# Moving half of the weight splitting from the first graph stage into the expert stage

### What is the reference?

```python
x = x + _L0_gnn_ref(_layernorm(x), adj, W1, b1, ...)      # first and second graph stage
x = x + _L0_ffn_ref(_layernorm(x), Wg, bg, W1, b1, W2, b2) # gate stage, expert stage
x = x + _L1_gnn_ref(_layernorm(x), adj, Wg0, bg0, Wg1, bg1, Wih, Whh, bih, bhh)  # third graph, LSTMs
x = x + _L1_ffn_ref(_layernorm(x), ...)

def _L0_ffn_ref(x, Wg, bg, W1, b1, W2, b2):
    topk_scores, topk_idx = jax.lax.top_k(jnp.einsum('bsd,ed->bse', x, Wg) + bg, 2)
    ...
    for e in range(8):
        h = jax.nn.relu(jnp.einsum('bsd,hd->bsh', x, W1[e]) + b1[e])
        y = jnp.einsum('bsh,dh->bsd', h, W2[e]) + b2[e]
        out = out + combine[..., e:e + 1] * y
```

### Which lines change?

In the first graph stage only the experts' weights are split, in the same 16 turns, in pieces half as wide (128 x 512). Pieces 8 to 15 (adjacency, LSTM, graph weights) keep their width and are loaded, split and stored in the expert stage: one every fourth tile, with the cast on ScalarE and the subtraction on VectorE, and load and store issued by SyncE. The values in `split_parts` are the same.

```diff
--- before.py
+++ after.py
@@ -30,6 +30,7 @@
 FULL = TOK // S
 NT = (2 * TOK + E * (N - 1)) // N
 PIECE = 2 * FH
+HALF = FH
 ADJ, LSTM, GRAPH = E, E + 2, E + 6
 EPS = 1e-5
 BIG = 3.0e38
@@ -276,8 +277,8 @@
         gL = sb("gL", [P, 2, N], F32R)
         normed, xh, xl = sem("normed"), sem("xh"), sem("xl")
         agg, gh, gl, y, yev, sts = (sem(n) for n in ("agg", "gh", "gl", "y", "yev", "sts"))
-        raw = sb("raw", [P, 2, PIECE])
-        parts = sb("parts", [P, 2, 2, PIECE], F32R)
+        raw = sb("raw", [P, 2, HALF])
+        parts = sb("parts", [P, 2, 2, HALF], F32R)
         whi, wlo = sem("weights_high"), sem("weights_low")
         win = [sem(f"weights_in{u}") for u in range(2)]
         wout = [sem(f"weights_out{u}") for u in range(2)]
@@ -285,8 +286,8 @@
 
         def keep(sp, t):
             sp.wait_ge(wlo, t + 1)
-            sp.dma_start(split[t], parts[:, t % 2].rearrange("p y n -> p (y n)").bitcast(F32))\
-                .then_inc(wout[t % 2], 16)
+            sp.dma_start(split[t // 2].rearrange("p (y n) -> p y n", y=2)[:, :, t % 2 * HALF:(t % 2 + 1) * HALF],
+                         parts[:, t % 2].bitcast(F32)).then_inc(wout[t % 2], 16)
 
         @block.sync
         def _(sp):
@@ -295,7 +296,7 @@
             for t in range(B):
                 if t >= 2:
                     sp.wait_ge(wlo, t - 1)
-                sp.dma_start(raw[:, t % 2, :], d["tosplit"][:, t * PIECE:(t + 1) * PIECE]).then_inc(win[t % 2], 16)
+                sp.dma_start(raw[:, t % 2, :], d["tosplit"][:, t * HALF:(t + 1) * HALF]).then_inc(win[t % 2], 16)
                 if t:
                     keep(sp, t - 1)
             keep(sp, B - 1)
@@ -810,6 +811,11 @@
         hH, hL = sb("hH", [P, R, N], F32R), sb("hL", [P, R, N], F32R)
         yf = sb("yf", [P, 2, N])
         yt = sb("yt", [P, 2, K, P])
+        raw = sb("raw", [P, 2, PIECE])
+        parts = sb("parts", [P, 2, 2, PIECE], F32R)
+        rin = [sem(f"piece_in{r}") for r in range(2)]
+        rout = [sem(f"piece_out{r}") for r in range(2)]
+        rhi, rlo = sem("piece_high"), sem("piece_low")
         win = [sem(f"weights{r}") for r in range(WR)]
         bin_ = [sem(f"biases{r}") for r in range(WR)]
         xin = [sem(f"x_in{r}") for r in range(XR)]
@@ -835,6 +841,15 @@
             for j in range(WR):
                 load(j)
             for j in range(NT):
+                if j % 4 == 0 and 0 <= j // 4 - 2 < B - E:
+                    r = j // 4 - 2
+                    sp.wait_ge(rlo, r + 1)
+                    sp.dma_start(split[E + r], parts[:, r % 2].rearrange("p y n -> p (y n)").bitcast(F32))\
+                        .then_inc(rout[r % 2], 16)
+                if j % 4 == 0 and 0 <= j // 4 - 1 < B - E:
+                    r = j // 4 - 1
+                    sp.dma_start(raw[:, r % 2, :], d["tosplit"][:, (E + r) * PIECE:(E + r + 1) * PIECE])\
+                        .then_inc(rin[r % 2], 16)
                 if j + WR < NT:
                     sp.wait_ge(m2, (j + 1) * FJ)
                     sp.wait_ge(yfd, j + 1)
@@ -844,6 +859,7 @@
             keep(NT - 1)
             for r in range(2):
                 sp.wait_ge(yout[r], 16 * len(range(r, NT, 2)))
+                sp.wait_ge(rout[r], 16 * len(range(r, B - E, 2)))
 
         @block.gpsimd
         def _(pool):
@@ -902,6 +918,12 @@
                     act.wait_ge(yout[j % 2], 16 * (j // 2))
                 act.activation(yt[:, j % 2].rearrange("p k n -> p (k n)"), ps[7][:, :], ACT.Copy).then_inc(yev, 1)
 
+            def piece_high(r):
+                act.wait_ge(rin[r % 2], 16 * (r // 2 + 1))
+                if r >= 2:
+                    act.wait_ge(rout[r % 2], 16 * (r // 2))
+                act.activation(parts[:, r % 2, 0, :], raw[:, r % 2, :], ACT.Copy).then_inc(rhi, 1)
+
             x_high(0)
             hidden(0)
             hidden(1)
@@ -913,6 +935,8 @@
                 hidden(c + 3)
                 if j:
                     y_rows(j - 1)
+                if j % 4 == 2 and 0 <= j // 4 - 1 < B - E:
+                    piece_high(j // 4 - 1)
                 if j + 1 < NT:
                     hidden(c + 4)
                     hidden(c + 5)
@@ -946,6 +970,11 @@
                     dve.wait_ge(ytd, j - 1)
                 dve.tensor_scalar(yf[:, j % 2, :], ps[4 + j % 2][:, :], bias[:, j % WR, FJ:FJ + 1], None,
                                   ALU.add).then_inc(yfd, 1)
+
+            def piece_low(r):
+                dve.wait_ge(rhi, r + 1)
+                dve.tensor_tensor(parts[:, r % 2, 1, :], raw[:, r % 2, :], parts[:, r % 2, 0, :].bitcast(F32),
+                                  ALU.subtract).then_inc(rlo, 1)
 
             x_low(0)
             low(0)
@@ -961,6 +990,8 @@
                 if j + 1 < NT:
                     low(c + 4)
                     low(c + 5)
+                if j % 4 == 2 and 0 <= j // 4 - 1 < B - E:
+                    piece_low(j // 4 - 1)
             y_sum(NT - 1)
 
         @block.tensor
```

### What does the profiler show before the change?

How to read it: one execution, slowest core, us unless ns; L and a number is a source line. 1 busy time by engine, 2 the same in 40 slices (tenths; PEclk the granted TensorE clock), 3 DMA queues, 4 the chain that set the end, 5 groups by cost and what they waited for, 6 DMA issues and landing times. The chain is left out here.

```text
span 1370.0 us, 17683 instructions
## 1 busy us (share of the span) xinstructions
PE 1011.3 (74%) x4475; PEld 785.5 (57%) x4475; DVE 981.9 (72%) x2645; ACT 822.6 (60%) x1537; POOL 536.8 (39%) x529
## 2 busy tenths in 40 slices
PE   1784758575989999670687888988899935388851
PEld 1563447423878888550576776677887824255631
DVE  7565868895656666352677766877887877499978
ACT  3684857301878888461344447877787746277754
POOL 1354710004757777507777700111222113244424
PEclk9998965555999999885788999999999955599975
DMA  4596012103879888944232200000000000122102
GB/s 194 173 318 245 0 31 63 31 1 96 248 194 248 252 238 256 167 98 117 81 110 81 52 7 1 1 0 1 1 1 1 0 3 1 37 79 77 54 34 92
DMA packets 70099, 126.18 MB, mean 92 GB/s; under 512 B 14512, under 2 KB 51904, under 8 KB 62208
## 3 DMA queue, kind: packets, MB, share of 16 engines
q0 software_dynamic: 17008, 66.08, 17.8%
q1 hardware_dynamic: 53008, 59.14, 13.2%
HBM read 89.80 MB, written 35.39 MB: 91 GB/s over the span
## 5 line engine op out<-in xcount | busy, mean ns | idle before, releaser
L863 POOL DMA_INDIRECT e_xt<-token_rows,slot_token x156 | 159.7, 1024 | 188.9 <-POOLq L90 141.7
L939 DVE TENSOR_TENSOR e_hL<-e_hf,e_hH 128x512 fp32r<-128x512 f32 x156 | 107.9, 692 | 107.5 <-ACT e_hH L897 105.9
L1414 ACT ACTIVATE g_gates<-bank,lb 128x512 f32<-128x512 f32 (+1 forms) x252 | 141.5, 645 | 60.6 <-PE bank L260 56.4
L1390 POOL CAST g_xsL<-HL 128x512 fp32r<-128x512 f32 (+1 forms) x56 | 49.0, 878 | 242.2 <-PE bank L260 175.7
L1089 POOL DMA_INDIRECT f_y<-slot_rows,pos x128 | 124.1, 969 | 39.0 <-issue 39.0
L893 ACT ACTIVATE e_hf<-bank,e_bias 128x512 f32<-128x512 f32 x156 | 107.7, 690 | 20.5 <-PE bank L260 8.0
L258 PE MATMUL bank<-g_xsH,lwL 128*128 128x512 f32 (+1 forms) x204 | 75.4, 370 | 19.4 <-ACT g_xsH L1423 16.4
L1762 POOL TENSOR_TENSOR i_wL<-i_raw,i_wH 128x512 fp32r<-128x512 f32 x32 | 52.7, 1647 | 78.0 <-DVE i_wH L1803 44.3
L897 ACT ACTIVATE e_hH<-bank,e_bias 128x512 fp32r<-128x512 f32 x117 | 80.0, 684 | 0.0
L258 PE MATMUL bank<-e_hH,e_w 128*128 128x512 f32 x156 | 62.9, 403 | 16.7 <-DVE e_hL L939 16.5
L259 PE MATMUL bank<-g_xsL,lwH 128*128 128x512 f32 (+1 forms) x204 | 73.7, 361 | 0.0
(11 more groups left out here) (355 smaller groups left out, 3310.1 us busy)
## 6 DMA issues: line engine op xcount, KB each, us to landing
e_w<-split_parts POOLq DMA_DIRECT2D x39, 1024.0 KB, 5.9
split_parts<-b_parts SPq DMA_DIRECT2D x16, 1024.0 KB, 5.0
slot_rows<-e_yt SPq DMA_DIRECT2D x39, 256.0 KB, 4.4
b_raw<-in_tosplit SPq DMA_DIRECT2D x16, 512.0 KB, 5.9
i_raw<-in_hw SPq DMA_DIRECT2D x64, 128.0 KB, 2.1
XT<-in_x_tm SPq DMA_DIRECT2D x4, 1024.0 KB, 7.9
token_rows<-d_xt SPq DMA_DIRECT2D x16, 256.0 KB, 2.3
out_x<-j_o SPq DMA_DIRECT2D x16, 256.0 KB, 2.0
```

Source lines behind the costliest of these rows:

```text
L863: pool.indirect_dma_start(out=xt[:, j % XR, k, :], out_offset=None, in_=xs, in_offset=bass.IndirectOffsetOnAxis(ap=res.slot_token[:, c:c + ...
L939: dve.tensor_tensor(hL[:, c % R, :], hf[:, c % 2, :], hH[:, c % R, :].bitcast(F32), ALU.subtract).then_inc(lod, 1)
L1390: pool.tensor_copy(w.shaped(xsL[:, v % XR, 0:w.n]), w.tokens(res.HL, g, c, s).bitcast(F32))\
L1414: ins = act.activation(gates[:, k % GR, gate, 0:w.n], ps[4 * u + gate][:, 0:w.n], ACT.Tanh if gate == 2 else ACT.Sigmoid, bias=res.lb[:, o ...
```

### How long did it take before?

| | |
|---|---|
| median of the timed runs | 1372.48 us |
| the profiled execution: own time, span | 1371.64 us, 1370.0 us |
| PE busy over the span | 1011.3 us (74%) |
| DVE busy | 981.9 us (72%) |
| ACT busy | 822.6 us (60%) |
| POOL busy | 536.8 us (39%) |
| granted TensorE clock over the span | 0.839 |
| first graph stage, 42 to 131 us: PE, ACT, DVE busy | 71.04, 59.88, 51.81 us of 89 |
| expert stage's DVE subtraction L939, 128x512 | 692 ns each, x156 |
| expert stage's ACT high part L897, 128x512 | 684 ns each, x117 |
| expert stage's weight load, 1 MB | 5.9 us median to landing, x39 |
| first graph stage's load and store of a piece | 5.9 and 5.0 us median to landing, x16 each |

### Faster or slower?

Change in run time: +0.47%.

| | before | after |
|---|---|---|
| timed runs, median (range) | 1369.61 us (1364.36 to 1376.76), 20 runs | 1376.11 us (1368.21 to 1387.06), 20 runs |
| ratio after/before | | 1.0047, interval 1.0026 to 1.0068 |
| the profiled execution: own time, span | 1371.64, 1370.0 us | 1384.42, 1382.8 us |
| first graph stage ends (the first c_mv) | 131.08 us | 126.31 us |
| first and last output tile of the expert stage | 347.69, 614.77 us | 342.19, 624.87 us |

The change costs 0.47%, about 6.5 us. It sits in two stages: 4.8 us are won in the first graph stage (12 were forecast), and in this trace 15.6 are lost in the expert stage.

What follows compares the result with a forecast made beforehand. It took the two-buffer split ring to pace the first graph stage and TensorE to be nearly always busy in the expert stage. 12 us saved less 7 given back made 5 faster, 1367 us, range 1357 to 1378.

Steps and rivals of the forecast that it cites:

- 12 were forecast: First graph stage: 8.5 us saved over 15 turns and 3.5 at the stage's end, together 12.
- prediction of 5 us faster: Whole kernel: 12 us saved, 7 given back, 1367 us; chance 0.47 of faster by over 0.5%.
- 12 us won against 7 given back: First graph stage saves 12 us; expert stage loses 4 for the passes and 3 for the traffic.
- What paced the first graph stage before: First graph stage: a two-buffer ring sets the pace, 9.73 us for two turns; TensorE waits for b_xL behind the cast.
- A turn falls to about 4.3 us and 15 turns save 8.5: First graph stage: halved pieces drop the ring to about 3 us, a turn to about 4.3, saving about 8.5.
- The stage's end gives back 3.5 us: First graph stage's end: next stage starts ten us after the last matmul began; halved pieces should give back 3.5.
- 0.5 us a piece, 4 in all: Expert stage: eight full pieces' passes on ScalarE and VectorE charged 0.5 us each, 4 in all.
- ScalarE's idle share: Expert stage: a pass of about 1.1 us on ScalarE against about 1 us of slack per 6.4 us tile.
- one chain, hidden value to matmul: Expert stage: a 1.2 us VectorE pass against about 0.8 us between a hidden value's low part and its matmul.
- 3 us for the traffic: Expert stage: 12 MB moved lifts 240 GB/s to 300; a store and load meet padding tiles near 550-590 us; charged 3.
- The rival with saturated DMA engines: Expert stage: 40 us of DMA work against 35 idle, gathers delayed, longer padding stall, 20 us lost, 1380; slower given 0.17.

### Why the prediction of 5 us faster was wrong

The kernel became 0.47% slower, 1376.1 against 1369.6 us, inside the stated range of 1357 to 1378 but with the change in the other direction. The main cause is the added half of the change, the eight pieces of weights that are loaded, split and stored in the expert stage. It costs 0.99% when it is put alone into the kernel before (1387.7 us against 1373.6 on the same chip, interval 0.68 to 1.30%), about 14 us. The removed half, halved pieces in the first graph stage, gives back 4.8 us in the traces (the next stage starts at 126.3 instead of 131.1). That makes 9 where 6.5 were measured, within the intervals. The prediction had 12 us won against 7 given back: both sums failed, by about 7 us each. In what follows the expert stage's 39 tiles are counted by their outputs, 6.40 us apart when nothing is in the way, and a starved tile is one in which an engine waits for a DMA; the longest such wait is at tile 33. Point by point:

- **What paced the first graph stage before: right.** A ring of two buffers, load, cast, subtraction and next load, took 9.7 us for two turns, and TensorE waited for the low part of x, which stood behind the cast. With half pieces no cast waits for its load in the steady turns, and the ring no longer sets the pace.
- **"A turn falls to about 4.3 us and 15 turns save 8.5": wrong, and this is the first step that failed.** The turn went from 4.95 to 4.89 us, and the last matmul started 1.4 us earlier. A new limit took the ring's place: VectorE's subtraction of two SBUF operands, the low part of x, took 1.55 us instead of 0.69, starting 0.29 us into GpSimd's subtraction of the piece and ending 0.55 after it. Before, the cast was held up by its load and the low part of x followed it at once, 0.16 us ahead of GpSimd's start; with the load early, the cast ran first, then came a wait of 0.37 us for the high part of x, and GpSimd got in between. The prediction had no term for the two engines' overlap. With the cast moved behind the low part of x, and nothing else changed, it took 0.69 us again, a turn 4.41 us, the stage ended at 116.5 instead of 126.3, and the kernel took 1370.3 us (ratio to before 0.9994, interval 0.9966 to 1.0022). The Trainium skill, "SBUF — State Buffer", section "Who interferes with whom", says that a VectorE instruction with two SBUF inputs contends with a GpSimd instruction that reads SBUF, and that issue order decides who blocks. These traces agree, with 1.55 us where GpSimd's starts first and 0.69 where VectorE's does.
- **"The stage's end gives back 3.5 us": right.** From the start of the last matmul of the first graph stage to the next stage it is 7.0 us instead of 10.4.
- **"0.5 us a piece, 4 in all" for the passes in the expert stage: half of what the steady tiles show.** The durations of the cast and the subtraction were right (1.05 us on ScalarE, 1.22 on VectorE), the slack was not. The tile with the pass takes 7.23 us instead of 6.40 and the next one 6.64: 1.07 a piece, 7.5 for the seven outside the starved tiles. Of it, 0.60 is TensorE waiting to turn y, because VectorE's sum of y stands behind the 1.22 us subtraction. This wait was 5.0 us, in eight times, with the passes alone, and 0.8 us, once, with the loads and stores alone, as in the kernel before. The prediction had compared the passes with ScalarE's idle share and with one chain, hidden value to matmul, and had not followed the output y, the next thing VectorE does after the subtraction. In time, though, the passes alone cost 1.8 us (interval -1.9 to 5.3), and the 4 us charged lie inside that.
- **"3 us for the traffic": too low, but only in company.** The loads and stores alone cost 0.27% (interval 0.01 to 0.52), 3.7 us, and the passes alone 0.13% (interval of -0.14 to 0.39), 1.8 us; together they cost 0.99%. **Adding the two terms up, 4 and 3, is the second step that failed:** the sum of 7 is near the 5.5 that the two cost one at a time, and together they cost 14. The traces show two places. Ahead of each pass, the piece's load and store delay an earlier store of output rows, ScalarE waits for it, and the cast stands right behind: tiles 17 and 21 took 7.30 and 7.22 us with both and 6.40 with the passes alone. With the traffic alone such a delay was made good in the next tiles; with a pass there it was not. Over the tiles 14 to 24 that is 4.9 us of excess with both, against 3.3 for the passes and -0.8 for the traffic. The larger place is the starved tiles. ScalarE's waits for stores of output rows, over the whole stage, were 15.0 us with the passes alone, 30.2 with the traffic alone, 36.2 with both, and 25.2 and 22.1 in two traces of the kernel before. With passes alone tile 33 took 19.7 us, with both 31.0, and in the two traces of the kernel before 26.1 and 27.4. A reading that fits, inferred and not shown by itself: a slower TensorE lets the DMA engines run ahead and so repays part of its delay in the starved tiles, unless their spare time is filled, here with 12 MB more. With a piece every third tile, so that no load or store of a piece falls near tile 33, that tile took 21.0 us, but tiles 19, 20 and 25 were long in that trace, and the time stayed 0.61% over before. So this one other placement gained nothing; others were not tried.
- **The rival with saturated DMA engines, which lost 20 us in the expert stage for 1380 us**, named the right stage and a loss nearer to the measured 14 than the forecast's 7, but its mechanism held only in part. The gathers were not delayed: from 340 us to the end of the stage TensorE waited 4.0 us for tokens, against 5.8 before; it was the stores of output rows that landed late. From 342 to 548 us the engines' mean share went from 0.83 to 0.89, at 278 GB/s. For 20 us of that it was 0.99 at 319 GB/s and TensorE stayed busy, and with the traffic alone the tiles 19 to 24 held 6.40 us. The longer last stall that it named is there, 30.5 against 26.1 and 27.4 us at tile 33.

A second run bears out the 14 us. With the cast moved, the first graph stage ended 14.6 us earlier than in the kernel before, and the whole kernel was level with it.

What stays open is the split of the 14 us between the tiles of the pieces and the starved tiles, and what makes the stores land so late in the latter. The two traces of the kernel before differ by 3.8 us in this stage with nothing changed, and the profiled execution of the changed kernel was 8 us above its median.

### What carries over to other kernels?

When a late load is made early, look at what it had kept in order: the wait had placed VectorE's two-input subtraction ahead of GpSimd's, and a one-line change of order (the release of GpSimd's work behind the critical subtraction) was worth 0.5% of the time, more than the 4.8 us that halving the pieces had won without it. When passes are added to an engine with "idle time", follow the instruction queued right behind each one to the engine that waits for it; a pass of 1.2 us cost 0.6 on TensorE through a sum that had looked incidental. Two additions that each cost little may use the same spare time; measure them together: here 0.13% and 0.27% apart, 0.99% together.

### What did the runs show of the hardware beyond that?

- A VectorE subtraction with one operand in PSUM (the low part of the aggregated features, in the first graph stage) kept its 0.68 to 0.69 us where GpSimd's subtraction ran over it: in the kernel before it starts at 74.77, inside GpSimd's 74.33 to 77.12. The one with both operands in SBUF (the low part of x), started inside GpSimd's, took 1.54 to 1.61 us with GpSimd's of 1.28 to 1.29, and 2.11 once in the kernel before, with GpSimd's of 2.40. Where VectorE's started first it kept 0.69 us and GpSimd's was the longer one: 2.77 to 2.79 us in the steady turns before, against 2.34 and 2.38 in the last two, which no such subtraction meets.
- In the stalls the DMA engines are busy and move little: in the kernel before, from 555 to 590 us, a share of 0.93 at 142 GB/s, where the steady tiles have 0.83 at 240. What fills the engines' time there was not found. The length of such a stretch moves from run to run with nothing changed: 11.95 and 8.43 us at one tile, 26.1 and 27.4 at another.
